# Full-size stationary operands in the sums of a causal linear attention

### What does this kernel compute?

```python
Q = jax.nn.elu(_linear(x_norm, q_w, q_b)) + 1.0
K = jax.nn.elu(_linear(x_norm, k_w, k_b)) + 1.0
V = _linear(x_norm, v_w, v_b)
def step(carry, qkv):
    KV, Ks = carry
    q, k, v = qkv
    KV = KV + k[:, :, None] * v[:, None, :]
    Ks = Ks + k
    num = jnp.einsum('bf,bfd->bd', q, KV)
    den = jnp.sum(q * Ks, axis=-1, keepdims=True) + eps
    return ((KV, Ks), num / den)
```

### What was edited?

The key-value sum of each sequence takes all 128 columns of `kt` (keys of both sequences) as its stationary operand, and goes to a block of its own in PSUM; of each block only the 64 rows of that sequence are used. The state has two blocks of 128 partitions, in each of which the other sequence's half stays zero, so that the whole of `qT` can be the stationary operand. The state is updated by two adds on 64 partitions instead of one on 128. The scores still use 64 rows.

```diff
-        state = sb("state", [P, D + 1])
+        state = sb("state", [P, 2, D + 1])
...
         def kv_of(s, t):
-            return sums_of(s, t)[:, 0, D + 4:2 * D + 5]
+            return sums_of(s, t)[:, :, D + 4:2 * D + 5]
...
                 for q in range(2):
-                    rows = slice(F * q, F * q + F)
-                    pe.matmul(kv[rows, :], kt[:, t, rows], v1[:, q, t, :], start=True, stop=True)
+                    pe.matmul(kv[:, q, :], kt[:, t, :], v1[:, q, t, :], start=True, stop=True)
...
                 for q in range(2):
-                    rows = slice(F * q, F * q + F)
-                    last = pe.matmul(nums[:, q, :], qT[rows, cols], state[rows, :], start=False, stop=True)
+                    last = pe.matmul(nums[:, q, :], qT[:, cols], state[:, q, :], start=False, stop=True)
...
+            def add_state(kv):
+
+                for q in range(2):
+                    rows = slice(F * q, F * q + F)
+                    last = dve.tensor_tensor(state[rows, q, :], state[rows, q, :], kv[rows, q, :], ALU.add)
+                return last
+
...
-                    dve.tensor_tensor(state[:, :], state[:, :], kv, ALU.add).then_inc(state_sum, 1)
+                    add_state(kv).then_inc(state_sum, 1)
...
-                    dve.tensor_tensor(state[:, :], state[:, :], kv, ALU.add).then_inc(state_sum, 1)
+                    add_state(kv).then_inc(state_sum, 1)
...
-                    dve.tensor_scalar(state[:, :], state[:, :], carry[:, bass.ds(s, 1)], None, ALU.mult).then_inc(state_ready, 1)
+                    dve.tensor_scalar(state[:, :, :], state[:, :, :], carry[:, bass.ds(s, 1)], None, ALU.mult).then_inc(state_ready, 1)
...
-            dve.memset(state[:, :], 0.0).then_inc(state_ready, 1)
+            dve.memset(state[:, :, :], 0.0).then_inc(state_ready, 1)
```

### What does the profiler show before the change?

How to read it: one execution, slowest core, us unless ns; L and a number is a source line. 1 busy time by engine, 2 the same in 40 slices (tenths; PEclk the granted TensorE clock), 3 DMA queues, 4 the chain that set the end, 5 groups by cost and what they waited for, 6 DMA issues and landing times.

```text
span 661.6 us, 8705 instructions
## 1 busy us (share of the span) xinstructions
PE 611.7 (92%) x2624; PEld 396.0 (60%) x2624; DVE 482.1 (73%) x1635; ACT 289.3 (44%) x499; POOL 164.5 (25%) x202
## 2 busy tenths in 40 slices
PE   6769779999999999999999999999999998999897
PEld 4445646665665766666665666566665665665454
DVE  6889778688885878677885778778855778167554
ACT  4504634642465444642454444643455422542231
POOL 2444423410253023410244013410260104010000
PEclk9758769999999999989999899999999998999899
DMA  7210044000641037000730028110630027000631
GB/s 224 55 30 2 33 143 132 24 25 21 196 139 32 17 105 217 33 16 19 217 120 32 17 69 231 41 32 17 203 104 32 17 74 220 20 26 21 206 96 33
DMA packets 51135, 54.46 MB, mean 82 GB/s; under 512 B 6352, under 2 KB 32912, under 8 KB 51088
## 3 DMA queue, kind: packets, MB, share of 16 engines
q1 hardware_dynamic: 51088, 53.90, 26.8%
HBM read 44.96 MB, written 4.72 MB: 75 GB/s over the span
## 4 chain that ended last, share of the span: by engine, by line
PE 74%; DVE 12%; issue 4%; POOL 3%; ACT 3%; DMA 1%; SPq 1%; POOLq 0%; DVEq 0%; ACTq 0%
PE psCY L568 17%; PE psAB L369 10%; PE psAB L371 9%; PE psAB L370 8%; PE psR L507 7%; PE psR L469 3%; PE psR L523 2%; DVE hid L1230 2%; PE psR L398 2%; PE psR L474 2%; PE psR L465 2%; PE psP L412 2%; PE psP L448 2%; PE psP L420 2%; DVE x L1086 1%
## 5 line engine op out<-in xcount | busy, mean ns | idle before, releaser
L568 PE MATMUL psCY<-hid,w 128*128 128x512 f32 (+1 forms) x288 | 148.3, 608 | 0.8 <-DVE hid L1226 0.8
L786 ACT ACTIVATE g<-psAB 128x512 f32<-128x512 f32 x128 | 76.1, 594 | 159.5 <-PE psAB L371 151.8
L369 PE MATMUL psAB<-h_h,w_h 128*128 128x512 f32 x256 | 134.4, 525 | 12.2 <-DVE hid L1230 11.4
L1217 DVE TENSOR_TENSOR gu<-g,cbuf 128x512 f32<-128x512 f32 x104 | 71.2, 685 | 89.0 <-ACT g L786 88.2
L371 PE MATMUL psAB<-h_l,w_h 128*128 128x512 f32 x256 | 103.3, 403 | 0.0
L370 PE MATMUL psAB<-h_h,w_l 128*128 128x512 f32 x256 | 102.8, 401 | 0.0
L369 PEld LDWEIGHTS psAB<-h_h,w_h 128*128 128x128 f32 x256 | 49.0, 192 | 54.2 <-DVE hid L1230 23.9
L1230 DVE TENSOR_TENSOR hid<-psAB,gu 128x512 f32<-128x512 f32 x104 | 71.7, 689 | 8.3 <-DVE gu L1217 3.6
L507 PE MATMUL psR<-gf,f 128*128 128x512 f32 x128 | 64.0, 591 | 0.0
L568 PEld LDWEIGHTS psCY<-hid,w 128*128 128x128 f32 (+1 forms) x288 | 50.7, 192 | 22.1 <-issue 13.3
L745 ACT ACTIVATE gf<-psAB,f1bias 128x512 f32<-128x512 f32 x64 | 43.1, 686 | 39.9 <-PE psAB L371 33.2
(11 more groups left out here) (222 smaller groups left out, 1071.2 us busy)
## 6 DMA issues: line engine op xcount, KB each, us to landing
cbuf<-comb_rows SPq DMA_DIRECT2D x256, 128.0 KB, 3.0
xa<-in_x SPq DMA_DIRECT2D x16, 256.0 KB, 3.9
xb<-in_x SPq DMA_DIRECT2D x16, 256.0 KB, 4.9
Xo<-X SPq DMA_DIRECT2D x8, 512.0 KB, 3.9
out<-o SPq DMA_DIRECT2D x16, 256.0 KB, 2.3
X<-in_w1T SPq DMA_DIRECT2D x1, 512.0 KB, 5.5
Xo<-in_w3T SPq DMA_DIRECT2D x1, 512.0 KB, 6.4
w<-in_w2T SPq DMA_DIRECT2D x1, 512.0 KB, 6.6
```

What stands on the lines that cost most here:

```text
L369: pe.matmul(out, w_h, x_h, start=start, stop=False)
L568: pe.matmul(psY[:, :], w2[rows, uu, :], hid[rows, (2 * ALLU * c + n) % HIDS, :], start=(n % ALLU == 0), stop=(n % ALLU == ALLU - 1)).then_ ...
L786: act.activation(g[:, n % 2, :], psA[:, :], ACT.Silu).then_inc(silu_done, 1)
L1217: dve.tensor_tensor(gu[:, n % LATE, :], g[:, n % 2, :], cbuf[:, (UNITS * q + uu) % RING, :], ALU.mult).then_inc(gc_ready, 1)
```

### How long did it take before?

| what | before |
|---|---|
| median of 3 runs (lowest to highest) | 661.54 us (658.73 to 663.38) |
| profiled execution, its time and its span | 663.57 us, 661.6 us |
| TensorE matmul busy, share of the span | 611.7 us, 92% |
| TensorE weight load busy | 396.0 us, 60% |
| VectorE busy | 482.1 us, 73% |
| mean granted TensorE clock | 0.951 |
| chain of waits: PE, DVE | 74%, 12% |
| idle time of TensorE ahead of L465 that ended with x1 (L1086) | 2.6 us, 11 times |
| idle time of VectorE ahead of L1080 that ended with L474 | 4.7 us, 10 times |

### What happened to the run time?

New time over old: 1.0062, so slower.

The changed kernel takes 664.84 us (median of 15 runs, 663.33 to 668.82) and the kernel before 660.48 us (15 runs, 658.73 to 663.38): ratio 1.0062, 95% interval 1.0047 to 1.0077. It is slower by 0.6%, some 4.4 us.

What follows compares the result with a forecast made beforehand. TensorE, busy 92% of the span, was taken to bound the stretch. Per stage 0.8 us paid for VectorE's adds and later sums against 0.6 won gave about +1.5 us in all; forecast 662.5 us, range 655 to 670.

Steps and rivals of the forecast that it cites:

- three changes of operand size go: TensorE, one tile's sums: full-size operands remove three of four size changes; sums take 1.40 us instead of 1.43.
- its 0.12 us of delay: TensorE, expert product behind a tile's sums: the extra 0.12 us before its second pass goes as well.
- the slower case: TensorE's sums: full-size step is L469's 0.145 us, adding 0.4 us a tile, near 674; slower by over 1%: chance 0.17.
- 0.6 us in a stage are credited in full: TensorE's sums: 0.15 us less per tile, counted as 0.6 us won in a stage.
- the sums of a tile end later for VectorE: TensorE's sums, ahead of VectorE's work: they end about 0.07 us later.
- a further add costs 0.20 us: VectorE, state add ahead of x1: the second add costs its distance to the next instruction, 0.20 us.
- at three of four tiles, 0.27 us each: TensorE's waits for VectorE: three of four tiles pay 0.27 us each, 0.8 us in a stage.
- The faster case: VectorE ahead of x1: idle time swallows the adds, all 4.8 us remain, 656.7 us; faster by over 1%: chance 0.13.

### Why was the prediction right in direction and range, and short in size?

The main cause: the state add became two adds on VectorE, one from partition 0 and one from partition 64, and they stand ahead of x1, for which TensorE waits. With these adds alone and TensorE's old matmuls the kernel took 667.4 us, 6.9 more than before; with the full-size sums alone and a single add it took 660.4 us beside 660.5, no gain; both together took 664.8 us. "Full-size sums" are the matmuls with 128 rows and columns of stationary operand, and a stage is read from one `combF` to the next with TensorE at 2.4 GHz throughout (74.0 us before). In such a stage the two parts add up: 0.86 us more for the adds alone, 0.20 less for the sums alone, 0.64 more for both. The medians do not add up as well; how much of that is the clock and how much the stretches outside the whole stages is open.

- **What TensorE wins in a tile.** Forecast: three changes of operand size go, 0.15 us less per tile. Right in kind, a bit large: the sums of tiles 1 and 2 take 1.36 us instead of 1.43 (forecast 1.40), and the second pass of the expert product behind them follows 0.32 us behind the first instead of 0.35, where the forecast let all of its 0.12 us of delay go; so 0.10 in all. The sums of tile 3 take 1.26 instead of 1.44: they follow the down product of the experts, which is full-size too, and their first weight load starts 0.43 us ahead of their first pass. Behind the first four passes the groups start 0.45 us apart, 0.11 a pass, as forecast. With that the slower case, put near 674 us, falls (it took 0.145 us a pass, read from a group that followed a change of size): a full-size group behind another takes 0.61 us and not 0.71. In the kernel before, the last pass of one size and the first of the next start 0.20 us apart (394.08 and 394.28). That a size change costs such an empty stretch is in line with the Trainium skill, "TensorEngine Tiling (Array Packing)", Key Properties, which says that a change of tiling mode drains the engine.
- **What of it counts.** Forecast: 0.6 us in a stage are credited in full. This step failed. Full-size sums with a single add shorten a stage by 0.2 us only (73.8 beside 74.0), since TensorE then arrives earlier at waits for VectorE that were already tight: the sums of tile 1 began 0.05 us behind x1 both before (393.91 behind 393.86) and with the sums alone (391.50 behind 391.45). That the sums of a tile end later for VectorE was forecast at 0.07 us and measured at 0.11 (1.61 us from first start to last end, 1.50 before).
- **What VectorE pays.** Forecast: a further add costs 0.20 us, the distance from the old add to its successor. This term was mis-sized: from the first add to `den` it became 0.61 us, 0.41 more. An add of 0.29 us can be followed after 0.20 if the next instruction starts at the same partition; the add from partition 64 behind one from 0, and `den` from 0 behind that, each begin only after about 0.30. Two adds on all 128 partitions took 0.40, two on 64 partitions that both start at 0 took 0.39. The Trainium skill, "VectorE: DVE Perf Modes", "Two Vector instructions with no wait between them", states it as a model: an instruction whose operand starts in another quadrant (32 partitions) than the last one in the same memory is held until all earlier ones have finished. The rows agree: the adds from 0 and 64 end 0.58 us after the first start and `den` starts at 0.61, while with equal start partitions it starts at 0.39 to 0.40, before the second add has ended (0.47 to 0.48). The change also doubled the columns of the scaling of the state behind the last tile, 0.36 us instead of 0.29 once a stage, which the forecast left out; it is in the kernel with the full-size sums alone too, which was not slower.
- **How often it is paid.** Forecast: at three of four tiles, 0.27 us each (0.20 for the add, 0.07 for the later end of the sums), 0.8 us in a stage. The count was too high and the price too low. With the adds alone the stretch of tiles 1 to 3 grew by 0.84 us, twice 0.42: ahead of tile 1's sums and ahead of the down product behind tile 2. The place between them lost nothing, for VectorE's idle time ahead of `gu`, its next expert operation, which waits for ScalarE, took up the adds of tile 0: that idle time was 0.84 us before and 0.43 with the adds alone.
- **The sum.** Forecast 0.2 us more in a stage and 1.5 in all; measured 0.6 in a stage (74.6 beside 74.0) and 4.4 in the medians (664.84 beside 660.48 us). The forecast of 662.5 us does not follow from its own terms: 661.5 for the kernel before plus 1.5 is 663.0. Split by what was measured apart, the adds were forecast at three times 0.20, that is 0.60 us in a stage, and cost 0.86; the full-size sums were forecast at 0.6 won less three times 0.07 lost, that is 0.4, and won 0.2. So of the 0.45 us missed in a stage the adds make somewhat more than half, 0.26, and the gain that did not arrive the rest. It is luck that the adds came out no worse: a price twice too low met a count too high. The faster case, in which VectorE's idle time swallows the adds (656.7 us), came true at one place in a stage only, ahead of `gu`.

### What carries over to other kernels?

Time saved on the busiest engine ahead of a wait for another engine is not saved: in a loop where two engines hand work to and fro, follow the shortened piece to the next wait that was already tight. When an operation is split by partitions, look where each half starts: halves of 64 partitions at 0 and 64 cost 0.61 us here, where two on all 128 cost 0.40. And the state add is not needed for x1, ahead of which it stands; whether moving it behind x1 pays was not tried.

### What did the runs show of the hardware that I had not expected?

A short drop of TensorE's clock to 1.2 GHz inside a stage costs about 1.5 us (a stage of 75.5 us beside 74.0). In the profiled execution of before the granted clock fell to 0.50 at about 289 us and was back at 1.00 by 293, with TensorE busy all the while; it had been idle for 1.22 us up to 287.09, waiting for `hid`. The stages without a drop have the same idle time of 1.22 us, so what decides is not shown. The number of drops differs: three in the last six steps of the profiled execution of before and none in those of the one after, enough to hide the change in a comparison of those two; two in the kernel with two adds from partition 0 on 64 partitions and none in that with two adds on 128, though their stages at the full clock are alike (74.2 us). Among the 25 executions of the kernel before the mean clock lies between 0.951 and 0.961, and the three slowest (663.2 to 663.9 us) are the three at 0.951.

In the first stage the size of the operands went with the clock: from 30 to 40 us the sums on half arrays kept TensorE busy for 9.9 of 10 us at 1.2 GHz, and the full-size sums for 7.9 us with the clock back at 2.4 GHz from 34 us on. The kernel with the two adds alone kept 1.2 GHz there like the kernel before, and that with the full-size sums alone was back at 2.4 GHz like the kernel after. Why the clock rose earlier there is not shown.

And four passes that each use half of the columns or rows of the array start as closely as 0.06 to 0.07 us after one another ((0.44 - 0.27) / 3 and (0.49 - 0.27) / 3), against 0.11 for full-size passes; what they lose is the start of each change of size, so that for groups of four the two forms differ by only 0.07 us in a tile's sums.
